# Layer 0 attention: the first head's probability copy moves between the two heads' exponentials, and the octet loads are spread out

### What is the reference?

```python
xn = _layernorm(x)
# _L0_attn_ref
qkv = clip(xn @ Wqkv.T, -8, 8); q, k, v = split(qkv)
q = layer_norm(q, q_ln_w, q_ln_b); k = layer_norm(k, k_ln_w, k_ln_b)
scores = einsum('bhqd,bhkd->bhqk', q, k) * scale + slopes * rel
probs = softmax(where(causal, scores, -1e30))
s = einsum('bhqk,bhkd->bqhd', probs, v).reshape(B, S, D) @ Wout.T
# _L0_ffn_ref
g = silu((silu(xn @ gate) * (xn @ up)) @ down)   # gate, up, down dequantised: (w - z) * s
x = x + s * g
# layer 1: rotary attention with 32 query and 8 key heads, and a binarised linear gate
```

### What was edited?

In ACT's program the copy of pair s-1's first turned head (`turned_hi(s - 1, 0)`) stood at the second third of step s, behind both heads' exponentials, the delayed copy of the hidden activations and what the first third has for ACT. It now stands between the exponentials of head 0 and those of head 1. In the SyncE queue, the transfers of one octet are issued in four parts of two, at thirds (0, 0), (0, 2), (1, 1) and (2, 0) counted from every fourth step, and octet 1 is issued one projection batch later.

```diff
--- before.py
+++ after.py
@@ -502,18 +502,23 @@
                     sp.dma_start(d["qs"][b, 2 * kk:2 * kk + 2, c, hl, :, :].rearrange("k p n -> p k n"),
                                  src[:, kk, :].bitcast(F32).rearrange("p (k n) -> p k n", k=2)).then_inc(stored[kk], 16)
 
-            def load_octet(n):
+            OCTET_AT = ((0, 0), (0, 2), (1, 1), (2, 0))
+
+            def load_octet(n, part=None):
                 b, o, at = n // NO, n % NO, n % 2
-                for stored in (hi_stored[o // 2], lo_stored[o // 2]):
-                    sp.wait_ge(stored, 16 * (2 * b + 2))
-                if n >= 2:
-                    sp.wait_ge(s_done, PAIRS * (n - 1))
-                else:
-                    sp.wait_ge(w_lo, len(BY_POOL))
-                    sp.wait_ge(wq_lo, len(BY_DVE))
+                if not part:
+                    for stored in (hi_stored[o // 2], lo_stored[o // 2]):
+                        sp.wait_ge(stored, 16 * (2 * b + 2))
+                    if n >= 2:
+                        sp.wait_ge(s_done, PAIRS * (n - 1))
+                    else:
+                        sp.wait_ge(w_lo, len(BY_POOL))
+                        sp.wait_ge(wq_lo, len(BY_DVE))
                 for e in range(2):
                     rows = slice(e * DH0 * PAIRS, (e + 1) * DH0 * PAIRS)
                     for hl in range(2):
+                        if part not in (None, 2 * e + hl):
+                            continue
                         to = slice(64 * e + 32 * hl, 64 * e + 32 * hl + 32)
                         q = d["qs"][b, o, 0, hl, rows, :].rearrange("(d m) n -> d (m n)", m=PAIRS).unsqueeze(1)
                         sp.dma_start(qT[at][to, :, :].bitcast(F32).rearrange("p m n -> p (m n)"),
@@ -552,11 +557,11 @@
                     store_qk(b - 1, 1, 1)
                 if b == 2:
                     load_octet(0)
-                    load_octet(1)
                     load_z(1)
                 if b == 3:
                     load_raw_w(1)
                     load_s(1)
+                    load_octet(1)
                 store_qk(b, 0, 0)
                 store_qk(b, 0, 1)
             for s, slot in enumerate(PLAN):
@@ -576,8 +581,8 @@
                             sp.dma_start(d["s0"][b, :, j, :], src[:, :]).then_inc(s_stored, 16)
                         elif use[0] == "R":
                             store_qk(use[1], *use[2])
-                    if s % 4 == 0 and s >= 4 and p == 0 and s // 4 + 1 < NOC:
-                        load_octet(s // 4 + 1)
+                    if s >= 4 and (s % 4, p) in OCTET_AT and s // 4 + 1 < NOC:
+                        load_octet(s // 4 + 1, OCTET_AT.index((s % 4, p)))
                     for t in WEIGH.get(3 * s + p, ()):
                         sp.wait_ge(summed1, t + 1)
                         sp.dma_start(d["x1"][t * P:(t + 1) * P, :], x_in[:, t, :]).then_inc(x1_stored, 16)
@@ -859,10 +864,11 @@
                     turned_hi(s - 2, 1)
                 if s < NS:
                     exps(s, 0)
+                if 0 <= s - 1 < NS:
+                    turned_hi(s - 1, 0)
+                if s < NS:
                     exps(s, 1)
                 for p in range(3):
-                    if p == 1 and 0 <= s - 1 < NS:
-                        turned_hi(s - 1, 0)
                     for it, half in late:
                         hidden_hi(it, half)
                     late = []
```

### Where does the old version spend its time?

One profiled execution on the slowest core, in us unless ns is written; L12 is line 12 of the kernel. 1 busy time (PEld: TensorE's weight loads), 2 busy tenths in 40 slices (PEclk: granted clock), 3 DMA queues, 4 the chain that ended last, 5 costly groups with the idle time before them and its releaser, 6 DMA issues.

```text
span 1194.5 us, 19758 instructions
## 1 busy us (share of the span) xinstructions
PE 1125.6 (94%) x6680; PEld 920.3 (77%) x6680; DVE 850.9 (71%) x2371; ACT 567.2 (47%) x1421; POOL 579.5 (49%) x435
## 2 busy tenths in 40 slices
PE   6997899998999999678999999999999999999998
PEld 5786777876877877557888888788888887888886
DVE  6976576766676666577686777676776777676777
ACT  4425455454545456153544535445545454454353
POOL 5766754453536352273733534627345436255241
PEclk9998999999999999889999999999999999999999
DMA  7257555526353431340200201102003002011021
GB/s 254 99 186 212 144 179 137 171 80 174 107 177 119 130 98 72 110 152 1 80 10 16 73 1 36 54 1 63 27 2 87 2 18 71 1 44 45 1 89 71
DMA packets 47619, 101.37 MB, mean 85 GB/s; under 512 B 6048, under 2 KB 14880, under 8 KB 47520
## 3 DMA queue, kind: packets, MB, share of 16 engines
q1 hardware_dynamic: 47520, 100.11, 27.6%
HBM read 85.40 MB, written 14.68 MB: 84 GB/s over the span
## 4 chain that ended last, share of the span: by engine, by line
PE 35%; DVE 8%; ACT 6%; POOL 3%; issue 3%; DMA 2%; SPq 0%; DVEq 0%; ACTq 0%; POOLq 0%
PE c_gp L147 8%; PE c_gp L149 8%; PE c_gp L148 8%; ACT c_pr L1505 4%; PE c_gp L1439 3%; DVE c_cross L1612 3%; POOL a_w_l L1774 2%; PE c_s_ps L1412 2%; PE c_t_ps L1429 2%; DVE c_p_l L1651 2%; DMA c_w_raw<-in_w 2%; PE c_gp L1443 1%; DVE c_q_rot L1619 1%; PE c_s_ps L147 1%; PE c_s_ps L149 1%
## 5 line engine op out<-in xcount | busy, mean ns | idle before, releaser
L147 PE MATMUL c_gp<-xnT_h,a_w_h 128*128 128x512 f32 x384 | 156.3, 407 | 6.8 <-DVE c_v_l L1623 5.0
L149 PE MATMUL c_gp<-xnT_h,a_w_l 128*128 128x512 f32 x384 | 152.8, 398 | 0.0
L148 PE MATMUL c_gp<-xnT_l,a_w_h 128*128 128x512 f32 x384 | 151.9, 396 | 0.0
L1505 ACT ACTIVATE c_pr<-c_pr,c_negm 128x128 f32<-128x128 f32 (+1 forms) x256 | 113.0, 443 | 40.4 <-DVE c_negm L1634 40.1
L1774 POOL TENSOR_TENSOR a_w_l<-c_w_raw,a_w_h 128x512 fp32r<-128x512 f32 x77 | 99.7, 1300 | 59.1 <-ACT a_w_h L1480 59.1
L794 ACT ACTIVATE a_pr<-a_pr,a_negm 128x128 f32<-128x128 f32 (+1 forms) x256 | 98.9, 449 | 57.3 <-DVE a_negm L943 57.3
L1785 POOL TENSOR_TENSOR c_q_rot<-c_q_rot,c_cross 128x512 f32<-128x512 f32 x64 | 82.9, 1296 | 85.4 <-DVE c_q_rot L1619 85.3
L1612 DVE TENSOR_TENSOR c_cross<-c_gp,c_sin 64x512 f32<-64x512 f32 x160 | 110.2, 689 | 7.1 <-PE c_gp L149 3.5
L949 DVE TENSOR_TENSOR a_pT_l<-a_t_ps,a_pT_h 128x384 f16<-128x384 f32 x128 | 71.2, 556 | 60.3 <-ACT a_pT_h L800 57.9
L147 PE MATMUL c_gp<-a_w_h,c_oT_h 128*128 128x512 f32 x256 | 104.6, 409 | 0.0
L1634 DVE CUSTOM_DVE_ANT_0 c_pr<-c_s_ps,c_causal 128x128 f32<-128x128 f32 (+1 forms) x256 | 73.9, 354 | 40.4 <-PE c_s_ps L1412 39.5
(11 more groups left out here) (185 smaller groups left out, 3116.4 us busy)
## 6 DMA issues: line engine op xcount, KB each, us to landing
c_w_raw<-in_w SPq DMA_DIRECT2D x77, 256.0 KB, 2.6
a_qT<-qs SPq DMA_DIRECT2D x64, 128.0 KB, 3.4
a_kT<-qs SPq DMA_DIRECT2D x64, 128.0 KB, 3.6
a_raw_z<-in_gu_z SPq DMA_DIRECT2D x14, 512.0 KB, 4.6
a_raw_w<-in_gu_w SPq DMA_DIRECT2D x14, 512.0 KB, 3.7
a_raw_s<-in_gu_s SPq DMA_DIRECT2D x14, 512.0 KB, 4.1
qs<-a_qs_h SPq DMA_DIRECT2D x16, 256.0 KB, 2.5
qs<-a_qs_l SPq DMA_DIRECT2D x16, 256.0 KB, 2.3
```

What stands on the lines that cost most here:

```text
L147: pe.matmul(out, lh, rh, start=(k == ks[0]), stop=False)
L148: pe.matmul(out, lh, rl, start=False, stop=False)
L149: last = pe.matmul(out, ll, rh, start=False, stop=(k == ks[-1]))
L1505: act.activation(pr[:, c, at], pr[:, c, at], ACT.Exp, bias=negm[:, s % 2, i:i + 1], scale=-1.0, accum_out=psum[:, s % 2, i:i + 1]).then_in ...
```

### What were the times without the change?

| | |
|---|---|
| time, median of 3 | 1193.55 us (1193.25 to 1195.89) |
| the profiled execution | 1196.6 us, span 1194.5 us |
| PE busy | 1125.6 us (94%) |
| PE weight load busy | 920.3 us (77%) |
| DVE busy | 850.9 us (71%) |
| ACT busy | 567.2 us (47%) |
| POOL busy | 579.5 us (49%) |
| DMA | 101.37 MB, mean 85 GB/s |

### What was predicted before the run?

In layer 0's head steps TensorE, the busiest engine, was taken to be stopped almost only by waits for DVE's low part. Terms 10 + 1 + 1 - 2 = 10 us off 1193.55 gave 1183.5 us, range 1176 to 1191.5 us.

### Faster or slower?

Change in run time: +0.21%.

The change takes 1197.13 us (median of 20 runs) beside 1194.12 us for the kernel before (20 runs): ratio 1.0021, 95% interval 1.0012 to 1.0030, so slower by 0.2%. The profiled execution took 1197.18 us (span 1195.3 us), at the median of the change; that of the kernel before took 1196.6 us (span 1194.5 us), 2.5 us above its median. The two traces therefore differ by 0.8 us in span, and what they show is where stops stand, not the whole 3 us.

What follows compares the result with a forecast made beforehand.

Steps and rivals of the forecast that it cites:

- 0.5 us off each of 21 stops, 10 us: Layer 0 head steps: ACT's earlier copy shortens each of TensorE's 21 waits for DVE's low part by 0.5 us, 10 us.
- PE waits for DVE's low part, DVE waits for ACT's copy: Layer 0 head steps: TensorE loses 21.0 us in 21 stops for the low part; DVE waits 55.4 us for copies.
- Spreading removes part of the 9.1 us of waits for raw weights: Layer 0: spreading octet loads cuts DVE's 9.1 us of waits for raw weights; perhaps 1 us of it reaches PE.
- Less idle time may return 1 us of clock: Layer 0, 110 to 400 us: with less PE idle time, granted clock may rise, saving 1 us.
- The cost of the later tanh: Some 5 even steps where a gate ends in the first third: swish and low part 0.46 us later, costing 2 us.
- The way to a slower kernel that the prediction named: ACT waits for PE, delaying tanh and hidden copies; low part 0.46 us later in a dozen more steps; slower: chance 0.06.

### Why was the prediction wrong?

**Main cause.** The forecast gain of 10 us came from ACT's earlier copy, and ACT's order alone gained nothing that can be measured: 1.0005 times (0.9992 to 1.0018). The 0.2% comes with the wide spread of the octet loads together with the new order of ACT. With ACT's order and the later octet 1 but no spread the kernel took 0.9994 times the kernel before; with the whole octet part but ACT's old order 0.9995; with both 1.0021 (and 1.0040 without the later octet 1, which lies in all three and so hides some 0.1 to 0.2% of what the rest costs; the spread quite alone wasn't tried). Issuing the four parts of an octet at four thirds in a row instead of over seven took the change from 1.0021 to 1.0000 (intervals 1.0012 to 1.0030 and 0.9985 to 1.0014, which overlap by 0.0002). Against the kernel with the parts close together the largest place is one: the last two transfers of octet 10 stand in the SyncE queue behind a load of scales that waits for POOL. They land at the very moment PE needs them, PE stands 2.1 us, and in both kernels that have the wide spread and the new order together the granted clock then falls (0.71 over the next step). The two steps take 14.0 us; with the parts close together they take 10.0 us. That is 4.0 us. Against the kernel with the octet part and ACT's old order, which has a stop for octet 10 as well (2.0 us), the change loses 5.2 us by the end of layer 0: 1.5 us at this place, and 3.0 us in steps 42 and 49, where DVE waits 1.75 and 2.54 us for raw weights instead of 0.71 and 0.00 and PE idles 1.2 and 1.6 us longer. Why the clock stayed at 1.00 behind this stop with ACT's old order isn't settled; each of these is one trace.

**"0.5 us off each of 21 stops, 10 us" failed.** This is the term that was far too large. ACT's order alone measured 1.0005 times (0.9992 to 1.0018), and PE's waits for the low part went from 21.0 to 26.0 us. The copy did come earlier (at 412.14 us instead of 412.81 in one even step that starts within 0.03 us in both traces), and where only ACT held the low part up it helped as forecast: outside the steps with raw weights and the first ones the stops fell from 5.5 to 4.0 us, and eight steps got shorter by 4.1 us. But 13.4 of the 21 us stood in ten steps where DVE first does the subtraction of raw weights, 1.23 us long and mostly behind a wait for their load. There an earlier copy finds DVE busy or waiting. And the time won in step 40 came back in step 42: the raw weights arrived at about the same distance from POOL's product (10.9 and 11.3 us), so DVE waited 1.99 instead of 0.64 us for them and PE's stop grew with it. The prediction read "PE waits for DVE's low part, DVE waits for ACT's copy" and multiplied; it didn't ask what else DVE waits for in the same steps.

**Another loop stands behind the stops; how much it decides is not shown.** Weights go round in a loop: DVE subtracts, POOL multiplies, the next weights are loaded, DVE waits for them. With the subtraction moved behind the low part, and ACT's order as before, the stops were 23.2 us instead of 21.0; the largest, 3.38 us in step 4, came by way of POOL, which had waited 6.36 us before a product of weights. Three laps of the loop take 35.5 to 38.1 us in the nine kernels, while the stops inside them are placed quite differently. That would fit a loop that sets the pace of steps 2 to 11. But the subtractions stand at fixed steps of DVE's program, so the length of these laps is also the length of these steps, and the table can't tell which drives which. No kernel with a shorter lap was tried.

**"Spreading removes part of the 9.1 us of waits for raw weights" held for the octet part alone and was outweighed.** With that part alone these waits were 7.2 us. Beside ACT's order the spread took them from 14.5 to 13.4 us with the later octet 1, and from 14.8 to 14.7 us without it. It was ACT's order that raised them, to 14.8 us alone: DVE comes earlier to the same loads. The forecast added the two savings as if neither touched the other, and this term, 1 us to the good, came out as 4.3 us more waiting (13.4 us). The spread had its price too: scales landed in 4.7 us (median) with the octet part alone and in 5.2 us in the change, 4.1 us before. One place gained as meant: steps 30 to 33 took 21.8 us instead of 26.2 with the octet part alone, as the scales were no longer queued behind eight octet transfers; 2.9 us of this was idle time of PE and 1.5 us a step that had run at a clock of 0.78 before. In the change it was paid back in steps 39 and 40 and in the longer laps of the start. What helped elsewhere was the later octet 1, which the prediction left out: it lets the second job's zeros be issued 6 us earlier (75.8 instead of 81.8 us) and is worth 4.6 to 4.7 us in steps 0 to 11 (79.6 us against 75.0 with ACT's order, and 82.3 against 77.7 with the spread too).

**Octets arriving late wasn't considered.** The prediction counted the spread as a gain only. Before, octet 10 landed 10.8 us ahead of its scores (323.4 for 334.2); in the change it was the wait itself, and octet 3 landed 0.1 us ahead. With the parts close together octet 10 landed 6.6 us ahead.

**"Less idle time may return 1 us of clock" failed in sum.** The clock went from 0.98 to 1.00 between 200 and 300 us and from 1.00 to 0.98 between 300 and 400 us. Part of what layer 0 saves isn't seen at the end either: the rest of the kernel behind it took 718.9 us before and 719.7 us in the change, and 719.3 to 721.2 us in the kernels that ended layer 0 at 470 to 472 us. In the change the mean clock from 484 to 495 us was 0.60, before 0.69.

**The cost of the later tanh was about right.** Forecast were 2 us, in some 5 even steps in which a gate ends in the first third, at the copy's 0.46 us each. Steps 14, 26 and 46 got 0.39 us longer in the kernels with ACT's order, step 62 by 0.11 us; in step 42 it adds to the wait for weights. The way to a slower kernel that the prediction named (about 1199 us) supposed a dozen such steps more; they didn't come. That the time moved towards it is no support for it: the loss came from elsewhere.

### What carries over to other kernels?

A wait of the busy engine is worth removing only if the engine that causes it has nothing else to wait for in the same stretch: sort the stops by what the releasing engine did just before, and look for a loop (load, subtract, multiply, load again) in which a saved stop comes back at the next load. Before transfers are spread in a shared queue, list for each group the landing and the first use, and the waits of what stands ahead of the last part: a group that had 11 us to spare can end with none, and one stop of 2 us can cost 4 us. Take a change of several parts apart before its time is explained; here one part won about 5 us early on, and the other two cost nothing measurable one without the other, and together they lost it.

### What wasn't expected of the hardware

A stop of 2.15 us of PE behind a busy stretch was followed, at the next step, by a clock of 0.71 over 5.9 us in the change, and by 0.74 over 5.6 us after a stop of 2.5 us in the kernel with ACT's order and the spread; after a stop of 2.0 us in the kernel with the octet part alone the clock stayed 1.00. The change didn't bring this in: the kernel before shows 0.78 over 7.2 us after a stop of 2.03 us (step 33), and there the kernel with the octet part alone stays at 1.00, its step 33 1.5 us shorter. A 512 KB load of scales took 4.7 to 5.2 us (median) in the three kernels with the wide spread, 4.6 us with the parts close together, and 3.8 to 4.4 us in the five kernels that issued an octet in one go.
